# A fused transformer block on eight cores: both gates ahead of both ups, squares on ScalarE, and four small moves

## The chip, the cores and the metric

The kernel runs on all 8 cores of one Trainium2 chip, two dies of four cores. Each core works on 4 of 32 sequences, with the same program and weights, and no core talks to another. The metric is the device time of the slowest core, in microseconds (us). A core has TensorE (PE: matmuls; its weight loads are listed apart as PEld), VectorE (DVE), ScalarE (ACT), GpSimd (POOL) and SyncE (SP, which here issues the loads). PSUM is the memory that TensorE writes into, in eight banks.

## The reference

x has 32 sequences of 32 positions and 256 features. Two residual steps:

```python
x = x + attn(cond(x, cond_2048))          # two attentions of 16 heads of 16
x = x + ffn(cond2(x, cond_2048))          # a block with 16 heads of 128, then a quantised feed-forward
```

The first attention (`cond`) normalises its queries and keys, the second (`attn`) is causal and has biases. `cond2` is an attention and a feed-forward (256 to 1024 to 256, exact gelu), modulated by a condition. What the change touches most is the last step:

```python
def activation_quant(x):
    scale = 127.0 / jnp.clip(jnp.max(jnp.abs(x), axis=-1, keepdims=True), 1e-05, None)
    return jnp.clip(jnp.round(x * scale), -128, 127) / scale
def weight_quant(w):
    scale = 1.0 / jnp.clip(jnp.mean(jnp.abs(w)), 1e-05, None)
    return jnp.clip(jnp.round(w * scale), -1, 1) / scale
def bitlinear(x, w):
    return jnp.einsum('bsh,oh->bso', activation_quant(x), weight_quant(w))
x_norm = rmsnorm(x, norm_weight)
gate, up = jnp.split(bitlinear(x_norm, w_gate_up), 2, axis=-1)      # 704 columns each
return bitlinear(jnp.square(jax.nn.relu(gate)) * up, w_down)
```

## The kernel before

Each core holds its 4 sequences of 32 as one tile of 128 positions. Every engine has its own instruction list, written out by hand; nothing reorders them. An engine waits on counting semaphores (`wait_ge`), also for its own earlier results (on VectorE the counter `vector_steps`). All weights are loaded by SyncE's queue at the start, in one order, 18.6 MB a core. The stages follow each other:

- **First attention** (L321 to about L433 on TensorE). Scores come in two halves of the heads. ScalarE (L679 to L693) copies the queries, squares them, fills the values of four sequences into a block layout (`fill_values`, L668), makes the inverse root of the queries' sums (`inverse_root`, L655 and L657), and then the exponentials of both halves (L693). These wait for the scores times that root: the first half is multiplied on GpSimd (L293), the second on VectorE (L848). VectorE transposes each half (L853), TensorE multiplies with the values (L417).
- **Second attention.** The value projection `v_ps[1]` starts with a bias pass (L454, a matmul of one row), then come the scores, then two passes of weights (L459).
- **The head loop** (L573 to L590) goes over 4 groups of 4 heads. In pass g TensorE projects queries and keys of group g (L327), makes the weighted sums of group g-1 (`attend`, L537), projects values, makes the scores of group g (L527) and the output projection of group g-1 (`project_out`, L548). The scores of group g wait for VectorE's copy of the queries (`keep_q`, L931). VectorE also copies the weighted sums (`keep_a`, L969), makes the softmax (`soft_heads`, L942 to L960, the last being four transpositions), and quantises the gate and up weights in between (`quantise`, L996 to L1004).
- **Sizes of the quantised weights.** ScalarE sums the absolute values along rows; TensorE spreads the sums over the partitions by a matmul with ones (`sizes_spread`, L568); VectorE turns them into a scale (`unit`, L984 to L987). `sizes_spread(0)` and `unit(0)` (gate and up) stand in pass 2 of the loop, `sizes_spread(1)` and `unit(1)` (down) in pass 3, the last.
- **Feed-forward of `cond2`** (L597, L615) behind a layer norm. Eight blocks go through six banks (`HF_BANKS`).
- **Quantised feed-forward**, the tail. VectorE finds the largest of each row (L1063), joins it with the root from ScalarE (L781, L1067), scales and rounds x; TensorE transposes it and makes four blocks of 352 columns: gate first half, up first half, gate second half, up second half. Then relu, square, product, row maxima (L1102), the cap (L1105), scaling (L1112) and rounding (L1115) in two parts of 384 and 320 columns, transposition on TensorE (L634), a clip (L1118), the down matmuls (L640), and the result (L1123). Rounding is done by adding and taking away 12582912.0 (`ROUND`).

`keep_warm(n, b)` (L333) issues n matmuls of a zero tile whose results nobody uses. The functions that the change touches:

## Time and profile before

| | before |
|---|---|
| runs (us) | 93.09, 93.72, 93.61 |
| median | 93.61 us |
| the profiled execution | 92.63 us |
| its span, slowest core (core 5) | 90.7 us (89.9 to 90.7 over the cores) |
| busy share of the span | PE 90%, PEld 70%, DVE 63%, ACT 37%, POOL 18% |

The profiled execution is one more run, with its own time. The span goes from the first to the last instruction; the rest of its time lies around it. A matmul's end is modelled, and the time in which a result passes through the array is counted as busy, so the share of PE is too high. A row of the timeline gives the start, the busy time, engine, line, operation, tiles and how many instructions were merged, and in brackets the idle time of the engine before it with what ended it.

### The profile page before, as it was taken

How to read it: one execution, taken by the hardware profiler on the slowest of the kernel's cores; microseconds unless marked ns; L12 is line 12 of the kernel's file. 1: busy time of each engine (PE TensorE's matmuls, PEld its weight loads, DVE VectorE, ACT ScalarE, POOL GpSimd, SP SyncE). 2: the span in 40 equal slices, each digit the busy share in tenths (PEclk: the TensorE clock that was granted, in tenths of full speed). 3: DMA queues.
4: the chain of work that ended last, by engine and by line, in shares of the span. 5: the costliest groups of instructions: out<-in, count | busy, mean ns of one | idle time of the engine just before them, and what ended most of it. 6: DMA issues, size and time to landing. Idle time of an engine off the chain costs nothing.

```text
span 90.7 us, 2053 instructions; the slowest of 8 cores (89.9 to 90.7 us)
## 1 busy us (share of the span) xinstructions
PE 81.9 (90%) x807; PEld 63.5 (70%) x807; DVE 57.2 (63%) x157; ACT 33.2 (37%) x83; POOL 16.5 (18%) x43
## 2 busy tenths in 40 slices
PE   5999989889988899999999999999998999959670
PEld 1587868678856697697699769966883999525140
DVE  0675058613866743286287779998768963787970
ACT  5120558433430414359506540503007585306000
POOL 6686406802400032000000000000000740000000
PEclk9999999999999999999999999999999999999995
DMA  1989989999999999999999999930000000000002
GB/s 43 165 240 327 263 255 347 399 315 359 325 305 363 337 336 329 341 369 331 298 385 345 320 314 347 314 141 4 0 0 0 7 0 0 0 0 0 4 0 58
DMA packets 4043, 18.78 MB, mean 207 GB/s; under 512 B 577, under 2 KB 962, under 8 KB 2754
## 3 DMA queue, kind: packets, MB, share of 16 engines
q1 hardware_dynamic: 3890, 18.59, 63.3%
q8 instruction: 6, 0.10, 0.5%
q10 hardware_dynamic: 144, 0.07, 0.3%
q14 instruction: 3, 0.02, 0.1%
HBM read 18.52 MB, written 0.13 MB: 206 GB/s over the span
## 4 chain that ended last, share of the span: by engine, by line
PE 69%; DVE 17%; ACT 5%; issue 5%; DVEq 0%; POOL 0%; POOLq 0%
PE ps L327 30%; PE ps L548 6%; PE ps L333 5%; PE ps L597 4%; PE ps L615 4%; PE ps L537 3%; ACT vblk L668 3%; PE ps L502 2%; PE ps L527 2%; PE ps L417 2%; PE ps L399 2%; PE ps L557 1%; PE ps L474 1%; PE ps L355 1%; PE ps L459 1%
## 5 line engine op out<-in xcount | busy, mean ns | idle before, releaser
L327 PE MATMUL ps<-xmT,w_qkv_g 128*128 128x128 f32 x112 | 13.4, 278 | 0.0
L333 PE MATMUL ps<-warm 128*128 128x512 bf16 x41 | 12.0, 434 | 1.1 <-POOL warm L253 1.1
L327 PEld LDWEIGHTS ps<-xmT,w_qkv_g 128*128 128x128 f32 x112 | 12.8, 192 | 0.1
L333 PEld LDWEIGHTS ps<-warm 128*128 128x128 bf16 x41 | 4.3, 108 | 5.5 <-issue 1.4
L735 ACT ACTIVATE kh<-ps,pack 128x128 f32<-128x128 f32 x16 | 4.6, 368 | 9.2 <-PE ps L327 7.2
L327 PE MATMUL ps<-w_qkv_g,xmT 128*128 128x512 f32 x16 | 7.6, 599 | 0.0
L316 POOL TENSOR_TENSOR xc<-mod,rows 128x256 f32<-128x256 f32 x1 | 1.4, 1430 | 33.3 <-DVE mod L875 33.3
L327 PE MATMUL ps<-ada_w,cond_rep 128*128 128x256 f32 (+1 forms) x28 | 6.4, 357 | 0.0
L548 PE MATMUL ps<-w_out,aT 128*128 128x256 f32 x24 | 5.9, 388 | 0.0
L931 DVE TENSOR_TENSOR qh<-ps,pack 128x512 f32<-128x512 f32 x4 | 2.8, 690 | 4.3 <-PE ps L327 4.3
L548 PEld LDWEIGHTS ps<-w_out,aT 128*128 128x128 f32 x24 | 4.4, 190 | 1.0 <-issue 0.5
L960 DVE STREAM_TRANSPOSE hpT<-hpr 32x128 f32<-32x128 f32 x16 | 4.8, 303 | 0.3
L327 PEld LDWEIGHTS ps<-ada_w,cond_rep 128*128 128x128 f32 x28 | 4.6, 192 | 0.5
L742 ACT ACTIVATE vh<-ps 128x512 f32<-128x512 f32 x4 | 2.4, 597 | 5.4 <-PE ps L327 5.4
L537 PE MATMUL ps<-hpT,vh 128*128 128x128 f32 x32 | 4.2, 275 | 0.0
L327 PEld LDWEIGHTS ps<-w_qkv_g,xmT 128*128 128x128 f32 x16 | 2.7, 190 | 2.0 <-issue 1.9
L655 ACT ACTIVATE rstd<-mv,eps 128x1 f32<-128x1 f32 x2 | 0.6, 295 | 9.4 <-DVE mv L901 9.4
L537 PEld LDWEIGHTS ps<-hpT,vh 128*128 128x128 f32 x32 | 4.0, 192 | 0.1
L597 PE MATMUL ps<-xmT,w_ff 128*128 128x128 f32 x32 | 3.8, 277 | 0.2 <-DVE xmT L913 0.2
L597 PEld LDWEIGHTS ps<-xmT,w_ff 128*128 128x128 f32 x32 | 3.6, 192 | 0.4 <-issue 0.4
L615 PE MATMUL ps<-w_ff,w_qkv 128*128 128x128 f32 x32 | 3.7, 275 | 0.0
L615 PEld LDWEIGHTS ps<-w_ff,w_qkv 128*128 128x128 f32 x32 | 3.7, 192 | 0.0
(190 smaller groups left out, 156.0 us busy)
## 6 DMA issues: line engine op xcount, KB each, us to landing
w_qkv_g<-in_w_qkv SPq DMA_DIRECT2D x4, 1536.0 KB, 28.2
w_out<-in_w_out SPq DMA_DIRECT2D x2, 1024.0 KB, 33.1
w_ff<-in_w_ff SPq DMA_DIRECT2D x2, 1024.0 KB, 39.9
ada_w<-in_ada_w SPq DMA_DIRECT2D x3, 512.0 KB, 11.1
wgu<-in_w_gate_up SPq DMA_DIRECT2D x1, 1408.0 KB, 26.8
rows<-in_rows SPq DMA_DIRECT2D x1, 1152.0 KB, 14.0
wdn<-in_w_down SPq DMA_DIRECT2D x1, 768.0 KB, 34.1
w_emb<-in_w_emb SPq DMA_DIRECT2D x2, 256.0 KB, 3.6
```

What stands on the lines that cost most here:

```text
L327: last = mm(dst, w, m, start=(k == 0), stop=(k == len(pairs) - 1))
L333: mm(ps[:, b, :], warm[:, :], warm[:, :].unsqueeze(1).broadcast_to([P, 4, P]), start=True, stop=True)
L399: last = mm(sc_ps[seq, g, k * 2 * T:(k + 1) * 2 * T], qT[pair, k, seq], kT2[pair, k, b, :, :].rearrange("p r t -> p (r t)"), start=(l == 1 ...
L537: last = mm(aT_by(g, h), vh[g % 2][:, h * DH:(h + 1) * DH], hpT[:, h, :], start=True, stop=True)
L548: last = mm(y3_ps, aT[g % 2][:, h, :], w_out[:, n, :], start=(n == 0), stop=(n == H - HG - 1))
L597: return mm(hf_ps[m], w_ff1[:, k, m * P:(m + 1) * P], xmT[:, k, :], start=(k == 0), stop=(k == KD - 1))
L615: last = mm(y4_ps[c], hT[:, m, :], w_ff2[:, m, COLS[c]], start=(m == 0), stop=(m == KF - 1))
L668: f(vblk[l - 1][seq, :, b, 0:HD], heads(v_ps[l - 1][seq, :]), ACT.Copy).then_inc(sem(f"vblk_made{l}"), 1)
L735: last = f(kh[g % 2][:, h, :], kh_ps[g % 2][:, h * N:(h + 1) * N], ACT.Identity, bias=qkv_b[:, n:n + 1])
L742: f(vh[g % 2][:, :], vh_ps, ACT.Copy).then_inc(sem("vh_kept"), 1)
L931: V.tensor_tensor(qh[g % 2][:, :, :], qh_ps[g % 2].rearrange("p (h n) -> p h n", n=N), qkv_b[:, g * HG:(g + 1) * HG].unsqueeze(2).broadcas ...
L960: last = V.transpose(hpT[seq, :, seq], hpr[seq, :, :])
```

## The change

Line numbers move by 2 to 12. In the order of the program:

- GpSimd writes one more constant (`round_to`, L259 after) ahead of the masks. Several semaphores of constants are merged into one counter.
- First attention: two value fills instead of one stand ahead of the root of the query sums.
- Second attention: the first weight pass of the values takes the bias's place ahead of the scores; the bias pass stands behind them.
- `sizes_spread(1)` goes from pass 3 of the head loop to behind the matmuls of `gate2`, into a bank of its own; `unit(1)` goes to just ahead of the quantising of the down weights. The fourth feed-forward block, which uses that bank, waits for it.
- x's row maximum is taken in two halves, the first while TensorE makes the second half; the factor 1e-5 is folded into the root. One filler matmul fewer there.
- Tail: the four blocks come in the order gate, gate, up, up. The second relu is a maximum with 0 on VectorE, both squares are on ScalarE, each half has one product on VectorE. One maximum goes over 705 columns, the last of which holds the lower limit. The factor 1/127 is folded into the inverse, `ROUND` is added in the scaling, and the second part's scaling is on ScalarE. One filler fewer behind the blocks.

```diff
             G.memset(ones[:, :], 1.0).then_inc(sem("consts_set"), 1)
+            G.memset(round_to[:, :], ROUND).then_inc(sem("consts_set"), 1)
...
-            mm(v_ps[1], ones[0:1, :], b_v2[0:1, :], start=True, stop=False)
+            mm(v_ps[1], o2T[:, 0, :], w_qkv2[:, V1, 0, :], start=True, stop=False)
             pe.wait_ge(sem("qT_kept2"), 1)
             pe.wait_ge(sem("kT_kept2"), 2)
             scores(2)
-            for k in range(KD):
-                last = mm(v_ps[1], o2T[:, k, :], w_qkv2[:, V1, k, :], start=False, stop=(k == KD - 1))
-            last.then_inc(sem("v_made2"), 1)
+            loaded(pe, "in_b_v2")
+            mm(v_ps[1], ones[0:1, :], b_v2[0:1, :], start=False, stop=False)
+            mm(v_ps[1], o2T[:, 1, :], w_qkv2[:, V1, 1, :], start=False, stop=True).then_inc(sem("v_made2"), 1)
...
             for g in range(1, NG):
-                if g >= 2:
-                    sizes_spread(g - 2)
+                if g == 2:
+                    sizes_spread(0)
                 project_qk(g)
...
             ada(2, 2, 4).then_inc(sem("mod_made_gate2"), 1)
+            sizes_spread(1)
             keep_warm(6, 7)
...
             for m in range(KF):
+                if HF_BANKS[m % 6] == 3:
+                    pe.wait_ge(sem("wmean_made"), 2)
...
-            keep_warm(10, 7)
+            keep_warm(9, 7)
...
-            for c in (0, 2, 1, 3):
+            for c in range(4):
                 accumulate(gu_ps[c], [(xqT[:, k, :], wguq[:, k, c * FH:(c + 1) * FH]) for k in range(KD)]
                            ).then_inc(sem("gu_made"), 1)
-            keep_warm(13, 7)
+            keep_warm(12, 7)
...
-            fill_values(1, 0, 1)
+            fill_values(1, 0, 2)
             act.wait_ge(sem("qsum_made"), 1)
             inverse_root(qr[:, :], qsum_ps.rearrange("p g k r -> p (g k r)"), HD, eps6, "qr_made")
-            fill_values(1, 1, B)
+            fill_values(1, 2, B)
...
-            for j in range(2):
-                act.wait_ge(sem("gu_made"), 2 * j + 1)
-                f(rg[:, j * FH:(j + 1) * FH], gu_ps[j], ACT.Relu).then_inc(sem("relu_made"), 1)
-            act.wait_ge(sem("relu_made"), 2)
+            act.wait_ge(sem("gu_made"), 1)
+            f(rg[:, 0:FH], gu_ps[0], ACT.Relu).then_inc(sem("relu_made"), 1)
+            act.wait_ge(sem("relu_made"), 1)
+            f(rg[:, 0:FH], rg[:, 0:FH], ACT.Square).then_inc(sem("relu_squared"), 1)
+            act.wait_ge(sem("second_relu"), 1)
             f(rg[:, FH:F], rg[:, FH:F], ACT.Square).then_inc(sem("relu_squared"), 1)
+            act.wait_ge(sem("consts_set"), ROUND_SET)
+            act.wait_ge(sem("hinv_made"), 1)
+            f(hid[:, HB * P:F], hid[:, HB * P:F], ACT.Identity, bias=round_to[:, :], scale=q8[:, 3:4]).then_inc(sem("h_scaled1"), 1)
...
             for g in range(1, NG):
-                if g >= 2:
-                    unit(g - 2)
                 if g == 2:
+                    unit(0)
                     quantise(0, 0)
...
             keep_mod(slice(2 * ADA + D, 3 * ADA), gate2_ps, "_gate2")
+            unit(1)
             for step in range(3):
                 quantise(2, step)
...
                 mark("z_made", V.tensor_tensor(z[:, COLS[c]], xc[:, COLS[c]], nw[:, COLS[c]], ALU.mult).then_inc(sem("vector_steps"), 1))
+                dve.wait_ge(sem("vector_steps"), at["z_made"])
+                mark("zmax_made", V.tensor_reduce(hmax2[:, c:c + 1], z[:, COLS[c]], AX.X, ALU.max, apply_absolute_value=True).then_inc(sem("vector_steps"), 1))
...
-            mark("zmax_made", V.tensor_reduce(col[S_ZMAX], z[:, :], AX.X, ALU.max, apply_absolute_value=True).then_inc(sem("vector_steps"), 1))
...
-            mark("xmax_made", V.tensor_scalar(col[S_MAX], col[S_STD], 1e-5, col[S_ZMAX], ALU.mult, ALU.max).then_inc(sem("vector_steps"), 1))
+            mark("xmax_made", V.tensor_scalar(col[S_MAX], hmax2[:, 0:1], hmax2[:, 1:2], col[S_STD], ALU.max, ALU.max).then_inc(sem("vector_steps"), 1))
...
+            V.tensor_scalar(rg[:, second], gu_ps[1], 0.0, None, ALU.max).then_inc(sem("second_relu"), 1)
+            for j, half in enumerate((first, second)):
+                dve.wait_ge(sem("gu_made"), 3 + j)
+                dve.wait_ge(sem("relu_squared"), 1 + j)
+                mark(f"hid_made{j}", V.tensor_tensor(hid[:, half], gu_ps[2 + j], rg[:, half], ALU.mult).then_inc(sem("vector_steps"), 1))
...
+            mark("hmax_made", V.tensor_reduce(hmax2[:, 0:1], hid[:, 0:F + 1], AX.X, ALU.max, apply_absolute_value=True).then_inc(sem("vector_steps"), 1))
...
+            mark("hpart_made", V.tensor_scalar(col[S_MAX], hmax2[:, 0:1], 1.0 / 127.0, None, ALU.mult).then_inc(sem("vector_steps"), 1))
...
+            V.reciprocal(col[S_INV], col[S_MAX]).then_inc(sem("hinv_made"), 1)
...
+                if j == 0:
+                    mark("h_scaled0", V.tensor_scalar(hid[:, first:end], hid[:, first:end], col[S_INV], ROUND, ALU.mult, ALU.add
+                                                      ).then_inc(sem("vector_steps"), 1))
...
+                else:
+                    dve.wait_ge(sem("h_scaled1"), 1)
+                V.tensor_scalar(hq[:, first:end], hid[:, first:end], ROUND, None, ALU.subtract).then_inc(sem("hq_made"), 1)
```

ScalarE in the first attention, from the query copy to the exponentials, before (`qr` is the root, `vblk` the values, `pr` the exponentials):

```order
L679 ACTIVATE qT<-ps 128x256 [waits qT_made1]
L681 ACTIVATE qsq<-qT 128x256 [waits qT_kept1]
L668 ACTIVATE vblk<-ps 32x16x16 [waits vblk_zeroed,v_made1]
L655 ACTIVATE qr<-ps,eps 128x16 [waits qsum_made]
L657 ACTIVATE qr<-qr 128x16 [waits logs_made]
L668 ACTIVATE vblk<-ps 32x16x16 [waits vblk_zeroed,v_made1]
L668 ACTIVATE vblk<-ps 32x16x16 x2
L693 ACTIVATE pr<-sc 128x256 [waits scaled1_0]
```

and after:

```order
L687 ACTIVATE qT<-ps 128x256 [waits qT_made1]
L689 ACTIVATE qsq<-qT 128x256 [waits qT_kept1]
L676 ACTIVATE vblk<-ps 32x16x16 [waits vblk_zeroed,v_made1]
L676 ACTIVATE vblk<-ps 32x16x16
L663 ACTIVATE qr<-ps,eps 128x16 [waits qsum_made]
L665 ACTIVATE qr<-qr 128x16 [waits logs_made]
L676 ACTIVATE vblk<-ps 32x16x16 [waits vblk_zeroed,v_made1]
L676 ACTIVATE vblk<-ps 32x16x16
L701 ACTIVATE pr<-sc 128x256 [waits scaled1_0]
```

One fill has gone ahead of the root; two are left between it and the exponentials.

TensorE at the turn from pass 2 to pass 3 of the head loop, before (`aT` are the copied weighted sums, `wsum` the sums of the weights' sizes):

```order
L548 MATMUL ps<-w_out,aT 128x256 [waits aT_kept,in_w_out0]
L548 MATMUL ps<-w_out,aT 128x256 x3
L568 MATMUL ps<-wsum,ones 128x1 [waits vh_kept,wsum_made]
L327 MATMUL ps<-xmT,w_qkv_g 128x128 [waits qh_kept,kh_kept,in_w_qkv_g3]
L327 MATMUL ps<-xmT,w_qkv_g 128x128 x15
L537 MATMUL ps<-hpT,vh 128x128 [waits aT_kept,hpT_made,vh_kept]
```

and after:

```order
L550 MATMUL ps<-w_out,aT 128x256 [waits aT_kept,in_w_out0]
L550 MATMUL ps<-w_out,aT 128x256 x3
L330 MATMUL ps<-xmT,w_qkv_g 128x128 [waits qh_kept,kh_kept,in_w_qkv_g3]
L330 MATMUL ps<-xmT,w_qkv_g 128x128 x15
L539 MATMUL ps<-hpT,vh 128x128 [waits aT_kept,hpT_made,vh_kept]
```

The matmul with ones now stands behind the matmuls of `gate2`, ahead of six fillers.

VectorE in the tail, from the first block that it uses to the last rounding, before (`w_qkv` and `hid` share a tile, `w_qkv_g` holds the rounded result `hq`, `q` the one-column values):

```order
L1093 TENSOR_TENSOR w_qkv<-ps,w_qkv 128x352 [waits relu_made,gu_made]
L1095 TENSOR_TENSOR w_qkv<-w_qkv 128x352 [waits vector_steps]
L1098 TENSOR_TENSOR w_qkv<-ps,w_qkv 128x352 [waits relu_squared,gu_made]
L1102 TENSOR_REDUCE hmax<-w_qkv 128x1 [waits vector_steps] x2
L1105 TENSOR_SCALAR q<-hmax,q 128x1 [waits vector_steps]
L1107 RECIPROCAL q<-q 128x1 [waits vector_steps]
L1112 TENSOR_SCALAR w_qkv<-w_qkv,q 128x384 [waits vector_steps]
L1115 TENSOR_SCALAR w_qkv_g<-w_qkv 128x384 [waits vector_steps]
L1112 TENSOR_SCALAR w_qkv<-w_qkv,q 128x320
L1115 TENSOR_SCALAR w_qkv_g<-w_qkv 128x320 [waits vector_steps]
```

and after:

```order
L1104 TENSOR_SCALAR w_qkv<-ps 128x352 [waits gu_made]
L1108 TENSOR_TENSOR w_qkv<-ps,w_qkv 128x352 [waits relu_squared,gu_made] x2
L1112 TENSOR_REDUCE hmax<-w_qkv 128x1 [waits vector_steps]
L1114 TENSOR_SCALAR q<-hmax 128x1 [waits vector_steps]
L1116 RECIPROCAL q<-q 128x1 [waits vector_steps]
L1122 TENSOR_SCALAR w_qkv<-w_qkv,q 128x384 [waits hinv_made]
L1127 TENSOR_SCALAR w_qkv_g<-w_qkv 128x384 [waits vector_steps]
L1127 TENSOR_SCALAR w_qkv_g<-w_qkv 128x320 [waits h_scaled1]
```

One product has become the relu, two maxima are one, and the second scaling is gone to ScalarE, for which the last rounding waits.

## Rows read from the trace of the kernel before

**Rows 1.** Timeline of core 5, first attention: start, busy us, engine, line.

```profile
13.73 0.27 ACT L655 ACTIVATE qr<-ps,eps 128x16 f32<-128x16 f32 x1 [1.00 <-PE ps L373]
...
14.28 1.21 ACT L668 ACTIVATE vblk<-ps 32x256 f32<-32x256 f32 x3
...
14.40 0.62 POOL L293 TENSOR_TENSOR sc<-sc,qr 128x256 f32<-128x256 f32 x1 [3.67 <-ACT qr L657]
...
15.20 0.50 DVE L848 TENSOR_TENSOR sc<-sc,qr 128x256 f32<-128x256 f32 x1
15.52 0.72 ACT L693 ACTIVATE pr<-sc 128x256 f32<-128x256 f32 x2
...
15.97 0.77 DVE L853 STREAM_TRANSPOSE pT<-pr 128x256 f32<-128x256 f32 x2 [0.26 <-ACT pr L693]
...
16.56 0.68 PE L417 MATMUL ps<-vblk,pT 128*32 128x68 f32 x32 [0.29 <-DVE pT L853]
```

**Rows 2.** Timeline of core 5, third pass of the head loop and the norm behind it.

```profile
53.10 1.99 PE L548 MATMUL ps<-w_out,aT 128*128 128x256 f32 x8
...
55.07 3.82 PE L327 MATMUL ps<-xmT,w_qkv_g 128*128 128x128 f32 x32
...
56.38 0.16 DVE L984 TENSOR_SCALAR wstat<-ps 128x1 f32<-128x1 f32 x1
...
56.77 0.95 DVE L996 TENSOR_SCALAR wgu<-wgu,wstat 128x1408 f32<-128x1408 f32 x1
...
59.13 0.68 DVE L931 TENSOR_TENSOR qh<-ps,pack 128x512 f32<-128x512 f32 x1
...
59.91 0.46 PE L527 MATMUL ps<-kh,qh 128*32 128x32 f32 x32
...
62.12 1.89 PE L548 MATMUL ps<-w_out,aT 128*128 128x256 f32 x8
...
62.29 1.25 DVE L960 STREAM_TRANSPOSE hpT<-hpr 32x128 f32<-32x128 f32 x4
...
63.85 1.05 PE L537 MATMUL ps<-hpT,vh 128*128 128x128 f32 x8
...
69.41 0.59 PE L480 MATMUL ps<-ident,xmod 128*128 128x128 f32 x2 [0.16 <-DVE xmod L908]
```

**Rows 3.** Timeline of core 5, the row maximum of x and ScalarE's root.

```profile
78.61 0.42 DVE L1063 TENSOR_REDUCE q<-w_emb 128x1 f32<-128x256 f32 x1
78.72 0.29 ACT L781 ACTIVATE q<-q 128x1 f32<-128x1 f32 x1
```

**Rows 4.** Timeline of core 5, the tail from the first relu on.

```profile
81.56 1.06 ACT L784 ACTIVATE w_qkv<-ps 128x352 f32<-128x352 f32 x2 [2.55 <-PE ps L327]
...
82.13 0.53 DVE L1093 TENSOR_TENSOR w_qkv<-ps,w_qkv 128x352 f32<-128x352 f32 x1 [0.64 <-PE ps L327]
...
82.65 0.50 ACT L786 ACTIVATE w_qkv<-w_qkv 128x352 f32<-128x352 f32 x1
...
83.69 0.94 DVE L1102 TENSOR_REDUCE hmax<-w_qkv 128x1 f32<-128x352 f32 x2
84.67 0.27 DVE L1105 TENSOR_SCALAR q<-hmax,q 128x1 f32<-128x1 f32 x1
...
85.91 0.38 DVE L1112 TENSOR_SCALAR w_qkv<-w_qkv,q 128x320 f32<-128x320 f32 x1
...
86.14 0.33 PE L634 MATMUL ps<-identb,w_qkv_g 128*128 128x128 bf16 x3 [0.91 <-DVE w_qkv_g L1115]
86.32 0.33 DVE L1115 TENSOR_SCALAR w_qkv_g<-w_qkv 128x320 bf16<-128x320 f32 x1
...
86.97 1.04 PE L640 MATMUL ps<-w_qkv_g 128*128 128x128 bf16 x12
87.08 0.36 DVE L1118 TENSOR_SCALAR w_qkv_g<-ps 128x384 bf16<-128x384 bf16 x1 [0.17 <-PE ps L634]
```

**Rows 5.** Stretch of core 5: length, PE, PEld, DVE, ACT, POOL, granted clock, DMA.

```profile
88.00:88.50 0.50, 0.01 (x1) 0.00 (x0) 0.50 (x2) 0.00 (x0) 0.00 (x0) 0.77 0.00 0
```

More of the change, by code:

```diff
@@ L38 @@
 NEG = -1e30
+LEAST = 1e-5
+WARM_SET, EPS_SET, ONES_SET, ROUND_SET = 1, 3, 4, 5
 VW = HD + 1
@@ L184, in build @@
         y3_last = [bank(1, cols=P), bank(2, cols=P)]
-        wsum_ps = bank(5, cols=3)
+        wsum_ps = [bank(5, cols=2), bank(3, cols=1)]
         def aT_by(g, h):
@@ L280, in _ @@
                     pool.wait_ge(sem("vblk_set"), l * B + b + 1)
-            G.memset(causalb[:, :], 0.0).then_inc(sem("causal_zeroed"), 1)
-            pool.wait_ge(sem("causal_zeroed"), 1)
+            G.memset(causalb[:, :], 0.0).then_inc(sem("draft_made"), 1)
+            pool.wait_ge(sem("draft_made"), 2)
             for b in range(B):
@@ L565, in sizes_spread @@
                 pe.wait_ge(sem("wsum_made"), (2, 3)[j])
-                pe.wait_ge(sem("vh_kept"), 2 + j)
+                if j == 0:
+                    pe.wait_ge(sem("vh_kept"), 2)
+                else:
+                    pe.wait_ge(sem("qh_kept"), NG)
                 cols = (slice(0, 2), slice(2, 3))[j]
-                mm(wsum_ps[:, cols], ones[:, :], wsum[:, cols], start=True, stop=True).then_inc(sem("wsum_spread"), 1)
+                mm(wsum_ps[j], ones[:, :], wsum[:, cols], start=True, stop=True).then_inc(sem("wsum_spread"), 1)
             feature_major(1)
@@ L1087, in _ @@
             dve.wait_ge(sem("vector_steps"), at["cube_inv"])
-            mark("least_made", V.tensor_scalar(col[S_LEAST], col[S_LEAST], 1e-5, None, ALU.mult).then_inc(sem("vector_steps"), 1))
+            mark("least_made", V.tensor_scalar(hid[:, F:F + 1], col[S_LEAST], 1e-5, None, ALU.mult).then_inc(sem("vector_steps"), 1))
             first, second = slice(0, FH), slice(FH, F)
             dve.wait_ge(sem("gu_made"), 2)
-            dve.wait_ge(sem("relu_made"), 1)
-            mark("up_gated", V.tensor_tensor(hid[:, first], gu_ps[2], rg[:, first], ALU.mult).then_inc(sem("vector_steps"), 1))
@@ L1094, in _ @@
-            dve.wait_ge(sem("vector_steps"), at["up_gated"])
-            mark("hid_made0", V.tensor_tensor(hid[:, first], hid[:, first], rg[:, first], ALU.mult).then_inc(sem("vector_steps"), 1))
-            dve.wait_ge(sem("gu_made"), 4)
-            dve.wait_ge(sem("relu_squared"), 1)
-            mark("hid_made1", V.tensor_tensor(hid[:, second], gu_ps[3], rg[:, second], ALU.mult).then_inc(sem("vector_steps"), 1))
-            for j in range(2):
-                half = slice(j * FH, (j + 1) * FH)
-                dve.wait_ge(sem("vector_steps"), at[f"hid_made{j}"])
-                mark(f"hmax_made{j}", V.tensor_reduce(hmax2[:, j:j + 1], hid[:, half], AX.X, ALU.max, apply_absolute_value=True).then_inc(sem("vector_steps"), 1))
@@ L1103, in _ @@
-            dve.wait_ge(sem("vector_steps"), at["hmax_made1"])
-            dve.wait_ge(sem("vector_steps"), at["least_made"])
-            mark("hcap_made", V.tensor_scalar(col[S_MAX], hmax2[:, 0:1], hmax2[:, 1:2], col[S_LEAST], ALU.max, ALU.max).then_inc(sem("vector_steps"), 1))
-            dve.wait_ge(sem("vector_steps"), at["hcap_made"])
-            mark("hinv_made", V.reciprocal(col[S_INV], col[S_MAX]).then_inc(sem("vector_steps"), 1))
-            dve.wait_ge(sem("vector_steps"), at["hinv_made"])
+            V.tensor_scalar(rg[:, second], gu_ps[1], 0.0, None, ALU.max).then_inc(sem("second_relu"), 1)
@@ L1110, in _ @@
+            dve.wait_ge(sem("vector_steps"), at["hmax_made"])
+            mark("hpart_made", V.tensor_scalar(col[S_MAX], hmax2[:, 0:1], 1.0 / 127.0, None, ALU.mult).then_inc(sem("vector_steps"), 1))
+            dve.wait_ge(sem("vector_steps"), at["hpart_made"])
+            V.reciprocal(col[S_INV], col[S_MAX]).then_inc(sem("hinv_made"), 1)
+            dve.wait_ge(sem("hinv_made"), 1)
             HALVES = ((0, HB * P, 0, HB), (HB * P, F, HB, KB))
             for j, (first, end, _, _) in enumerate(HALVES):
-                mark(f"h_scaled{j}", V.tensor_scalar(hid[:, first:end], hid[:, first:end], col[S_INV], 127.0, ALU.mult, ALU.mult
-                                                     ).then_inc(sem("vector_steps"), 1))
@@ L1114, in _ @@
-                dve.wait_ge(sem("vector_steps"), at[f"h_scaled{j}"])
-                V.tensor_scalar(hq[:, first:end], hid[:, first:end], ROUND, ROUND, ALU.add, ALU.subtract).then_inc(sem("hq_made"), 1)
+                if j == 0:
+                    mark("h_scaled0", V.tensor_scalar(hid[:, first:end], hid[:, first:end], col[S_INV], ROUND, ALU.mult, ALU.add
+                                                      ).then_inc(sem("vector_steps"), 1))
+                    dve.wait_ge(sem("vector_steps"), at["h_scaled0"])
+                else:
+                    dve.wait_ge(sem("h_scaled1"), 1)
```

48 lines of the change are left out of this document (24 added, 24 removed).

## The prediction

> **What bounds the kernel now.** I read the chain of waits first, to see which engine the end hangs on, then the timeline at the places that the diff touches. In the head loop (31 to 64 us) TensorE runs nearly without a pause; only there does a removed TensorE instruction count as such. In the third pass VectorE is late once: TensorE has finished the second group's weighted sum, yet its scores start at 59.91, 0.10 after VectorE's query copy ends at 59.13 + 0.68 = 59.81 [rows 2]. In the first attention ScalarE is late: its first exponential starts at 15.52, though its input from GpSimd is there at 14.40 + 0.62 = 15.02 [rows 1]. From the feed-forward's last products to the end VectorE is the chain, with single hops to ScalarE and TensorE; the products, maxima and scalings of the quantised feed-forward follow each other there [rows 4]. All eight cores show these places alike. So the sum has three terms: first attention, third pass, tail.
>
> **First attention: 0.12 us gained.** ScalarE idles 1.00 us before the root of the query sums (13.73) and then makes three value fills in 1.21 us, 0.40 each, ahead of the exponentials [rows 1]. One fill moves into that idle time, which hides it; without it the root, and all that follows, would be 0.40 late. The first exponential can then start at 14.28 + 0.80 = 15.08, just behind GpSimd's product, 0.44 earlier. Not all of it arrives. The second exponential needs VectorE's product, which ends at 15.20 + 0.50 = 15.70 whatever ScalarE does; with a hop of 0.03, an exponential of 0.42 (15.52 to 0.03 before 15.97) and another hop its transposition starts at 16.18. TensorE's first half started 0.59 after the first transposition (15.97 to 16.56); the second half, 0.34 of the row's 0.68, so starts at 16.77 and ends at 17.11. Before, TensorE ended at 17.24, because its first half had started late. Gain 0.12 to 0.13, I take 0.12; bounds 0 and 0.44, the whole shift.
>
> **The v bias behind the scores, and the constants: nothing.** One 256-column pass leaves the place ahead of the scores and another of 256 columns takes it; behind the scores it is the reverse. TensorE waits there for ScalarE's query copy both times. The fifth constant on GpSimd lies in front of masks that nobody waits for in the first microseconds. I take 0 for both, 0.05 either way.
>
> **Third pass: 0.37 us gained.** Two things leave it. TensorE loses the spreading of the down weights' size: from eight projection matmuls to the next group takes 55.07 - 53.10 = 1.97 us with it, and 63.85 - 62.12 = 1.73 in the fourth pass, which has none [rows 2]; 0.24 us. VectorE loses the three small instructions of `unit(1)`, from 56.38 to 56.77, 0.39 us. The query copy can start 0.39 earlier, at 58.74. Its input, the end of the projection, comes 0.24 earlier, and that too is just in time. So the scores start at 59.52 instead of 59.91. Behind them TensorE runs on without a break to the last weighted sum (63.85), which then starts 0.39 earlier if the probabilities are there. Their four transpositions ended at 62.29 + 1.25 = 63.54, 0.31 ahead; VectorE's softmax only moves by the 0.24 of TensorE, since the copy of the weighted sums stands between, so they end at 63.30, and TensorE is due at 63.46. I take 0.37. The lower bound is 0.12, half of TensorE's part and nothing of VectorE's; the upper is 0.39.
>
> What is moved has to be paid behind the loop. The spreading, 0.24, now stands between the gate matmuls and six filler matmuls, and behind the fillers TensorE waits 0.16 for the normalised rows (69.41) [rows 2]. The row counts the last filler's passage through the array, some 0.2 us more, as busy, so I take 0; without that cover 0.08. `unit(1)` delays the three passes over the down weights by 0.39, and behind them VectorE waits for TensorE's next product anyway; the fourth block of the feed-forward waits for `unit(1)` too, but TensorE works on three blocks first. I take 0 for both; without these covers 0.39.
>
> **The quantised x: nothing.** The maximum of 256 columns takes 0.42 and ends at 79.03. Half of it is now done early, beside TensorE, and the rest ends some 0.13 earlier. But the same instruction waits for ScalarE's root, which lands at 78.72 + 0.29 = 79.01 [rows 3]. Gain 0.02 at most; a second column operand costs about as much. Bounds 0.05 gained, 0.08 lost.
>
> **Tail: 0.43 us gained.** I go by the clock of the trace; the start of the first relu, 81.56, doesn't change [rows 4]. ScalarE: relu 0.47 (half of 1.06, less the wait between), square 0.50, square 0.50, with hops of 0.03 (82.62 to 82.65): they end at 82.03, 82.56 and 83.09. VectorE's relu of the second gate starts between 81.6 and 82.13, when that block had been used before, and takes the 0.53 of the product of the same width; so it ends between 82.13 and 82.66, and ScalarE is free for the second square at 82.56: a delay of 0 to 0.13, and I take none. The second product then runs from 83.12 to 83.65. One maximum over 705 columns: two over 352 take 0.94, one instruction's fixed part (0.16, from a one-column row [rows 2]) less is 0.78, so 0.87 between the two; it ends at 84.55, instead of 83.69 + 0.94 = 84.63. The cap had three column operands, 0.27, and becomes a multiplication of one column by a constant, 0.16, so it ends at 84.74 instead of 84.94. The reciprocal, unchanged, is ready 0.20 us earlier than before.
>
> Behind it VectorE loses the scaling of the second half, 86.32 - 85.91 = 0.41, to ScalarE. VectorE's rounding of the second half takes its place at 85.91 - 0.20 = 85.71 and ends at 86.04 instead of 86.65. ScalarE has from 84.98 to 85.68 for its 320 columns, 0.70 us; the square of 352 takes 0.50, and even with a whole one-column instruction added for the two column operands (0.29 [rows 3]) the rounding is only 0.09 late, which the next step hides. By the Trainium skill, ScalarE: Activation LUTs, What ACT_TABLE_LOAD costs, each column operand adds about 93 ns; an estimate from that page's figures is 0.64 us for this instruction, and the sum would be the same; no row of before has it.
>
> Not all 0.61 of the rounding arrives. The first transpositions come 0.20 earlier and end at 86.14 + 0.33 - 0.20 = 86.27; their clip (0.36 as the second's) ends at 86.66, the second clip by 87.02 instead of 87.44. TensorE's first six down matmuls start some 0.06 behind the first clip, at 86.72, and take some 0.34 (an estimate: the row's 1.04 for twelve holds a wait and the array's passage), so the second six start at 87.06 instead of 0.05 after 87.44. Gain 0.43. Bounds: 0.20 (only the first step) and 0.61 (the whole rounding). The two fillers that go cost nothing while TensorE waits behind them, 0.91 us before the first transpositions.
>
> **The sum.** 0.12 + 0.37 + 0.43 = 0.92 us. The profiled execution took 92.63 us, 90.7 of it span; it would take 91.71. The three runs shown are longer, 93.09 to 93.72, and their median, 93.61, lies 0.98 above the profile. Nothing in the change bears on what lies around the span, so I take the gain from the median: 92.69 us, 1.0% less. The runs scatter by 0.3 us either way, and 1% is about what a measurement of this kernel can tell from no change.
>
> **Rivals.** First, smaller: ScalarE becomes the bound of the tail, and VectorE's copies keep the third pass. Relu and two squares are now one chain on ScalarE, and a square of 0.6 instead of 0.5 would cost 0.2; with 0.24 in the third pass the gain is 0.12 + 0.24 + 0.23 = 0.59, and the time 93.0. For it: three dependent steps on one engine where two engines shared them. Against: the square's own row, 0.50, is no longer than VectorE's product, 0.53. The Trainium skill speaks against this part of the change: ScalarE: Activation LUTs, Rules for kernel authors, gives relu and products to VectorE; the row of the square does not bear that out for this width and these fp32 operands.
>
> Second, larger: in the first attention the full 0.44 arrives, if the second transposition overlaps the first as closely as before, and in the third pass 0.39. With the maximum at 0.78 the gain is 0.92 + 0.32 + 0.02 + 0.09 = 1.35, and the time 92.3. Against it stands VectorE's product at 15.70.
>
> Third, slower: TensorE's clock falls before the last matmuls. In the trace it falls between 88.0 and 88.5, behind the last one, from 2.4 to 1.2 GHz (granted 0.77 there, a mix of both [rows 5]), after a stretch in which TensorE mostly waited. With one filler fewer behind the blocks that stretch begins earlier, and the fall with it. If it falls before the transpositions, these (0.33 twice) and the down matmuls (1.04) take up to twice as long: 1.7 us, less 0.92 is 0.78 lost, 94.4 us. It decides from 86 us on; a fall after 87.4 costs nothing. That a quiet array loses its clock is what the Trainium skill says too (TensorE: Matmul & The Clock Gate, What's actually happening), and the trace agrees. Against it: the whole tail moves forward by up to 0.92, so the matmuls too come earlier.
>
> **How the numbers follow.** Forecast 0.62, smaller 0.17, larger 0.15, slower 0.06. The range goes from 92.0, the larger case with part of the scatter, to 93.4, the smaller with the scatter; the slower case and the edges are left out. The 1% line lies at 92.67, in the middle of the forecast: half of it (0.31) and all of the larger case lie beyond, 0.46; half of the slower case is over 1% slower, 0.03; the rest, 0.51, is within 1%.
>
> **What would show it.** After the change the first exponential should start at GpSimd's product, with TensorE's output matmuls 0.12 earlier; the third pass should show no VectorE wait before the scores; the maximum should be ready at the old time of ScalarE's root; the reciprocal should come some 3.4 us after the first gate block instead of 3.6, and VectorE's second rounding should follow its first at once. A wait of VectorE for ScalarE at the second product or the second rounding would show the first rival, a granted clock of 0.5 before the last matmul the third. What would make me wrong is a place where TensorE or VectorE waits that did not wait before.

## The result, and the profile after

| | before | after |
|---|---|---|
| median of 22 runs each, in turns on one chip | 93.57 us | 92.84 us |
| ratio | | 0.9944 (0.9917 to 0.9970, 95%) |
| the profiled execution | 92.63 us | 92.10 us |
| its span, slowest core | 90.7 us | 90.0 us (89.2 to 90.0) |

The ratio is worth 0.52 us (0.28 to 0.78) of 93.57: faster, by about half a per cent. The forecast was 92.69 us. Some runs, of either kernel, were over 1.5% above the fastest, in later series with a die's cores at a lower granted clock; such runs and such cores are left out of the ratios, stretches and mean spans here and below, so a ratio can differ from that of the medians.

Spans scatter from core to core, since the first scores start anywhere from 11.6 to 13.2 us, as the first loads land. The stretches behind that are steady: on cores that wait for no load they agree within 0.02 us. So I cut every core at six marks, and read the change from the stretches, as medians over the eight cores. A: from the first scores of the first attention to its softmax's inverse (VectorE's reciprocal). B: from there to the second attention's. C: from the weighted sums issued in pass 2 to those in pass 3. D: from there to the last ones. E: from the feed-forward to the first of the four gate and up blocks. F: from there to the first result. What lies between (second inverse to pass 1 14.59, pass 1 to 2 8.72, last weighted sums to feed-forward 6.36) is the same in all kernels on cores that wait for no load. Between pass 1 and 2 some cores do wait for weights: four cores in the trace before, by 0.11 to 0.51, and one in the trace after, by 0.30. The sum goes from the first scores to the first result and leaves these waits out.

| kernel | A | B | C | D | E | F | sum |
|---|---|---|---|---|---|---|---|
| before | 4.65 | 9.29 | 8.72 | 5.13 | 10.86 | 6.88 | 75.20 |
| after | 4.55 | 9.32 | 8.50 | 4.99 | 10.91 | 6.47 | 74.41 |
| tail_only | 4.66 | 9.29 | 8.72 | 5.13 | 10.85 | 6.48 | 74.80 |
| move_only | 4.65 | 9.29 | 8.50 | 4.99 | 10.86 | 6.88 | 74.84 |
| half_unit | 4.66 | 9.29 | 8.72 | 4.98 | 10.85 | 6.88 | 75.05 |
| best | 4.55 | 9.29 | 8.50 | 4.99 | 10.79 | 6.47 | 74.26 |

So the chain became 0.79 us shorter: 0.10 in A, 0.36 in C and D, 0.41 in F, less 0.03 in B and 0.05 in E.

The timeline of core 0 after the change, at the places of [rows 1]:

```profile
14.10 0.27 ACT L663 ACTIVATE qr<-ps,eps 128x16 f32<-128x16 f32 x1 [0.58 <-PE ps L376]
...
14.64 0.80 ACT L676 ACTIVATE vblk<-ps 32x256 f32<-32x256 f32 x2
...
14.76 0.62 POOL L296 TENSOR_TENSOR sc<-sc,qr 128x256 f32<-128x256 f32 x1 [3.88 <-ACT qr L665]
...
15.47 0.42 ACT L701 ACTIVATE pr<-sc 128x256 f32<-128x256 f32 x1
15.57 0.50 DVE L860 TENSOR_TENSOR sc<-sc,qr 128x256 f32<-128x256 f32 x1
...
16.11 0.42 ACT L701 ACTIVATE pr<-sc 128x256 f32<-128x256 f32 x1 [0.22 <-DVE sc L860]
...
16.57 0.93 PE L420 MATMUL ps<-vblk,pT 128*32 128x68 f32 x32
```

ScalarE is ahead now: its first exponential starts 0.09 behind GpSimd's product (14.76 + 0.62), its second waits 0.22 for VectorE's. Counted from the first scores of the core (13.01 here, 12.65 on core 5 before), TensorE starts earlier, 3.56 instead of 3.91 later, and takes longer, 0.93 instead of 0.68, since its second half waits for the second transposition.

The third pass, as in [rows 2]:

```profile
53.29 1.99 PE L550 MATMUL ps<-w_out,aT 128*128 128x256 f32 x8
...
55.12 3.73 PE L330 MATMUL ps<-xmT,w_qkv_g 128*128 128x128 f32 x32
...
56.57 0.95 DVE L1008 TENSOR_SCALAR wgu<-wgu,wstat 128x1408 f32<-128x1408 f32 x1
...
58.70 1.06 PE L539 MATMUL ps<-hpT,vh 128*128 128x128 f32 x8
58.95 0.69 DVE L943 TENSOR_TENSOR qh<-ps,pack 128x512 f32<-128x512 f32 x1
59.74 0.46 PE L529 MATMUL ps<-kh,qh 128*32 128x32 f32 x32
```

From the projections L550 to the scores it is 6.45 us instead of 6.81. The scores still start 0.10 behind VectorE's query copy.

The tail, as in [rows 4]:

```profile
81.45 0.46 ACT L791 ACTIVATE w_qkv<-ps 128x352 f32<-128x352 f32 x1 [2.61 <-PE ps L330]
81.75 0.52 DVE L1104 TENSOR_SCALAR w_qkv<-ps 128x352 f32<-128x352 f32 x1 [0.37 <-PE ps L330]
81.94 0.50 ACT L793 ACTIVATE w_qkv<-w_qkv 128x352 f32<-128x352 f32 x1
...
82.35 0.48 ACT L795 ACTIVATE w_qkv<-w_qkv 128x352 f32<-128x352 f32 x1
82.54 0.95 DVE L1108 TENSOR_TENSOR w_qkv<-ps,w_qkv 128x352 f32<-128x352 f32 x2 [0.27 <-ACT w_qkv L793]
83.58 0.89 DVE L1112 TENSOR_REDUCE hmax<-w_qkv 128x1 f32<-128x705 f32 x1
84.51 0.15 DVE L1114 TENSOR_SCALAR q<-hmax 128x1 f32<-128x1 f32 x1
84.69 0.16 DVE L1116 RECIPROCAL q<-q 128x1 f32<-128x1 f32 x1
...
84.95 0.65 ACT L798 ACTIVATE w_qkv<-w_qkv,round_to,q 128x320 f32<-128x320 f32 x1 [2.13 <-DVE q L1116]
85.35 0.62 DVE L1127 TENSOR_SCALAR w_qkv_g<-w_qkv 128x384 bf16<-128x384 f32 x2
85.85 0.51 PE L642 MATMUL ps<-identb,w_qkv_g 128*128 128x128 bf16 x6 [0.96 <-DVE w_qkv_g L1127]
```

Two rows of the tail before, on core 5, the last product and the reciprocal:

```profile
83.25 0.53 DVE L1098 TENSOR_TENSOR w_qkv<-ps,w_qkv 128x352 f32<-128x352 f32 x1
...
84.97 0.17 DVE L1107 RECIPROCAL q<-q 128x1 f32<-128x1 f32 x1
```

The reciprocal comes 84.69 - 81.45 = 3.24 after the first relu; before it was 84.97 - 81.56 = 3.41 ([rows 4] has the relu). The roundings follow each other at once. VectorE waits 0.27 for ScalarE, but at the first product, not at the second.

### The profile page after: what moved, and what is told of

Read it like the earlier page. It is cut to its first block and busy times, and to the rows that moved or that the text cites. A ratio compares the mean times of both kernels' runs of the same rounds, so it can differ in the third digit from the quotient of the medians.

```text
span 90.0 us, 2049 instructions; the slowest of 8 cores (89.2 to 90.0 us)
## 1 busy us (share of the span) xinstructions
PE 80.8 (90%) x805; PEld 62.0 (69%) x805; DVE 56.2 (62%) x156; ACT 33.8 (38%) x84; POOL 15.8 (18%) x44
## 5 line engine op out<-in xcount | busy, mean ns | idle before, releaser
L336 PE MATMUL ps<-warm 128*128 128x512 bf16 x39 | 11.1, 424 | 1.1 <-POOL eps L257 1.1
L319 POOL TENSOR_TENSOR xc<-mod,rows 128x256 f32<-128x256 f32 x1 | 0.7, 722 | 32.9 <-DVE mod L887 32.9
L550 PE MATMUL ps<-w_out,aT 128*128 128x256 f32 x24 | 5.9, 388 | 0.0
L550 PEld LDWEIGHTS ps<-w_out,aT 128*128 128x128 f32 x24 | 4.4, 190 | 1.0 <-issue 0.5
## 6 DMA issues: line engine op xcount, KB each, us to landing
rows<-in_rows SPq DMA_DIRECT2D x1, 1152.0 KB, 13.2
```

Of the source, the lines that this page charges most:

```text
L336: mm(ps[:, b, :], warm[:, :], warm[:, :].unsqueeze(1).broadcast_to([P, 4, P]), start=True, stop=True)
L550: last = mm(y3_ps, aT[g % 2][:, h, :], w_out[:, n, :], start=(n == 0), stop=(n == H - HG - 1))
```

## The experiments

For the ratios, each kernel ran in turns with the kernel before. The spans named below are means over these runs.

**One part alone.** `tail_only` is the kernel before with the new tail. The constant for ScalarE's scaling is written behind the masks there:

```diff
+            G.memset(round_to[:, :], ROUND).then_inc(sem("masks_made"), 1)
...
-            for c in (0, 2, 1, 3):
+            for c in range(4):
```

> The kernel before with the tail of the change alone (block order, relu on VectorE, squares on ScalarE, one maximum, second scaling on ScalarE; the constant for it is written behind the masks). My theory, that the tail's 0.41 us (6.88 to 6.47 from the transposition of the quantised x to the first result) is its own and is not paid for elsewhere: that stretch falls to 6.47 (6.42 to 6.52), all others stay, ratio 0.9956. Rival, that the tail gains only by what comes ahead of it (two halves of the maximum, the folded limit): 6.68 or more, ratio above 0.998.

F fell to 6.48 and nothing else moved; ratio 0.997 (0.9927 to 1.0014). The tail's gain is its own.

`move_only` moves the down weights' size, as in the change:

```diff
             ada(2, 2, 4).then_inc(sem("mod_made_gate2"), 1)
+            sizes_spread(1)
```

> The kernel before with the spreading matmul and the three small VectorE instructions of the down weights' size moved behind the head loop, alone. My theory: the stretch from the weighted sums of pass 2 to those behind pass 3 falls from 13.85 to 13.49 us, the stretches behind it (last weighted sums to feed-forward 6.36, feed-forward to the transposition of x 10.86) stay, ratio 0.9961. Rival, that the moved instructions are paid for behind the loop: 10.86 becomes 10.95 to 11.25 and the ratio 0.998 to 1.0.

C + D fell by 0.36, to 13.49, E stayed at 10.86; ratio 0.9977 (0.9944 to 1.001). What is moved costs nothing behind the loop.

`half_unit` leaves the spreading and the instruction that reads it in pass 3:

```diff
                     V.tensor_scalar(wstat[:, 1:2], wsum_ps[:, 2:3], 1.0 / (F * D), 1e-5, ALU.mult, ALU.max).then_inc(sem("wmean_made"), 1)
+            def unit_rest(j):
                 dve.wait_ge(sem("wmean_made"), j + 1)
...
+            unit_rest(1)
             for step in range(3):
                 quantise(2, step)
```

> The kernel before with the reciprocal and the 1/127 of the down weights' size moved behind the loop; the spreading matmul and the one VectorE instruction that reads it stay in pass 3. If VectorE's queue sets the third pass (my theory), its query copy starts 0.20 us earlier and the stretch of 13.85 us falls by 0.15 to 0.20. If TensorE's own list sets it (rival), the projections end as late as before and the stretch falls by 0 to 0.05.

C + D fell by 0.15, all of it in D; ratio 1.0005 (0.9957 to 1.0052). None of these three ratios is clear of 1: what these kernels show, they show by the stretches. VectorE does set the third pass. The timeline of core 0 of this kernel:

```profile
52.96 1.99 PE L548 MATMUL ps<-w_out,aT 128*128 128x256 f32 x8
...
56.44 0.96 DVE L997 TENSOR_SCALAR wgu<-wgu,wstat 128x1408 f32<-128x1408 f32 x1
...
58.35 0.53 DVE L1005 TENSOR_SCALAR w_qkv_g<-w_qkv_g 128x1408 bf16<-128x1408 bf16 x1
58.59 1.06 PE L537 MATMUL ps<-hpT,vh 128*128 128x128 f32 x8
58.85 0.69 DVE L931 TENSOR_TENSOR qh<-ps,pack 128x512 f32<-128x512 f32 x1
59.64 0.46 PE L527 MATMUL ps<-kh,qh 128*32 128x32 f32 x32
```

The row of L537 in the trace before, core 5:

```profile
58.72 1.06 PE L537 MATMUL ps<-hpT,vh 128*128 128x128 f32 x8
```

I count from L548, the output projection ahead of the third pass. VectorE's quantising starts 56.44 - 52.96 = 3.48 behind it, 0.19 earlier than before (56.77 - 53.10 = 3.67, [rows 2]). The query copy comes only 0.14 earlier, at 5.89 instead of 6.03. L537 is the next matmul behind the projections, so its start shows when the copy's input is done. It starts at the same place, 5.63 (58.59 - 52.96) against 5.62 before (58.72 - 53.10). The copy starts 0.26 behind it here and 0.25 behind it after the change, but 0.41 behind it before. So behind VectorE's queue the projections are late next. The whole move takes the spreading out of their way as well, and the copy comes at 5.66 (58.95 - 53.29, L550 being L548 there).

**The value fill** has no run of its own. Of the moved work it alone lies in A, beside one more constant, and A is 4.55 in the kernels that have it and 4.65 to 4.66 in those that lack it.

**The two losses.** In the changed kernel the last value pass of the second attention comes later, and ScalarE's first fill waits for it (core 0):

```profile
24.59 0.37 ACT L676 ACTIVATE vblk<-ps 32x256 f32<-32x256 f32 x1 [0.24 <-PE ps L462]
```

x's limit, the larger of the row maximum and the root, was an instruction with one column operand (core 5 before):

```profile
79.12 0.21 DVE L1067 TENSOR_SCALAR q<-q 128x1 f32<-128x1 f32 x1
```

`best` undoes both in the changed kernel:

```diff
-            mm(v_ps[1], o2T[:, 0, :], w_qkv2[:, V1, 0, :], start=True, stop=False)
+            mm(v_ps[1], ones[0:1, :], b_v2[0:1, :], start=True, stop=False)
...
-            f(q8[:, 0:1], q8[:, 0:1], ACT.Sqrt, bias=q8[:, 9:10], scale=LEAST ** 2 / D).then_inc(sem("std3_made"), 1)
+            f(hmax2[:, 2:3], q8[:, 0:1], ACT.Sqrt, bias=q8[:, 9:10], scale=LEAST ** 2 / D).then_inc(sem("std3_made"), 1)
...
-            mark("xmax_made", V.tensor_scalar(col[S_MAX], hmax2[:, 0:1], hmax2[:, 1:2], col[S_STD], ALU.max, ALU.max).then_inc(sem("vector_steps"), 1))
+            mark("xmax_made", V.tensor_reduce(col[S_MAX], hmax2[:, 0:3], AX.X, ALU.max, apply_absolute_value=True).then_inc(sem("vector_steps"), 1))
```

> The changed kernel with the bias pass of the second attention's values put back ahead of the scores, and x's limit taken as one maximum over three neighbouring columns (the root is written beside the two row maxima) instead of an instruction with two column operands. Theory, that both places lose a little in the change: the stretch between the two inverse roots falls from 9.32 to 9.29 us, that from the feed-forward to the transposition of x from 10.91 to 10.79, 0.15 us in all, ratio to the kernel before 0.993 (the changed kernel 0.9944). Rival, that these 0.03 and 0.05 are scatter between runs: both stretches stay at 9.32 and 10.91.

B went back to 9.29, E fell to 10.79; ratio 0.9932 (0.9901 to 0.9963). x's limit, first after the change (core 0), then in `best` (core 5):

```profile
78.95 0.27 DVE L1079 TENSOR_SCALAR q<-hmax,q 128x1 f32<-128x1 f32 x1 [0.22 <-ACT q L789]
```

```profile
78.96 0.16 DVE L1081 TENSOR_REDUCE q<-hmax 128x1 f32<-128x3 f32 x1 [0.22 <-ACT hmax L790]
```

The one-column instruction takes 0.27 with two column operands, where it took 0.21 with one; a maximum over three neighbouring columns takes 0.16. In both, VectorE idles 0.22 for ScalarE's root, so the early half of the maximum brought nothing.

**Inside the tail.** The next four kernels ran once each; F agrees over the eight cores of each within 0.01. `products_back` restores the order and the products of before:

```diff
-            for c in range(4):
+            for c in (0, 2, 1, 3):
...
-            V.tensor_scalar(rg[:, second], gu_ps[1], 0.0, None, ALU.max).then_inc(sem("second_relu"), 1)
...
+            mark("up_gated", V.tensor_tensor(hid[:, first], gu_ps[2], rg[:, first], ALU.mult).then_inc(sem("vector_steps"), 1))
```

> The changed kernel with the block order gate, up, gate, up, both relus and one square on ScalarE and three products on VectorE, as before the change; the one maximum over 705 columns, the folded 1/127 and ScalarE's scaling stay. The maxima start 2.13 us after the first relu in both traces, so my theory now is that this part, the one the change is named for, brings nothing: the stretch from the first block's matmul to the first result stays at 6.47 (6.44 to 6.52). The forecast's reckoning (second product 0.03 earlier) says the same within 0.03. Rival, that the new order is what lets the tail shrink: 6.70 to 6.88.

F was 6.64: my theory fell. The new products (their order, the relu on VectorE and the square on ScalarE together) bring 0.17. On core 0:

```profile
81.57 1.06 ACT L792 ACTIVATE w_qkv<-ps 128x352 f32<-128x352 f32 x2 [2.61 <-PE ps L330]
...
83.26 0.52 DVE L1109 TENSOR_TENSOR w_qkv<-ps,w_qkv 128x352 f32<-128x352 f32 x1
83.88 0.89 DVE L1113 TENSOR_REDUCE hmax<-w_qkv 128x1 f32<-128x705 f32 x1
84.80 0.15 DVE L1115 TENSOR_SCALAR q<-hmax 128x1 f32<-128x1 f32 x1
84.98 0.16 DVE L1117 RECIPROCAL q<-q 128x1 f32<-128x1 f32 x1
```

With the old products the reciprocal comes 3.41 after the relu, exactly as before, although the one maximum and the short cap are in. The one maximum starts 0.10 after the last product ends; in [rows 4] the first of two started at 83.69, while that product still ran (to 83.25 + 0.53 = 83.78).

`two_max` is the counterpart, the new products with two maxima and the old cap:

```diff
-            mark("hmax_made", V.tensor_reduce(hmax2[:, 0:1], hid[:, 0:F + 1], AX.X, ALU.max, apply_absolute_value=True).then_inc(sem("vector_steps"), 1))
+            for j in range(2):
...
+            mark("hpart_made", V.tensor_scalar(col[S_MAX], hmax2[:, 0:1], hmax2[:, 1:2], col[S_LEAST], ALU.max, ALU.max).then_inc(sem("vector_steps"), 1))
```

> The changed kernel with two maxima over 352 columns and the three-operand cap of before in place of the one maximum and the product with 1/127 (that factor is left out here, so the values are rounded more coarsely). Theory from the kernel with the old product order (its reciprocal came 3.41 us after the first relu, as before the change): the single maximum must wait for the last product to end, the first of two needs not, and so it is worth only 0.03 to 0.05; reciprocal 3.24 to 3.30 after the first relu, stretch from the first block's matmul to the first result 6.47 to 6.53. The forecast gave the maximum and the cap 0.20 of the tail: 6.60 to 6.67.

F was 6.47, as after the change; on core 0 the reciprocal again came 3.24 after the relu:

```profile
81.35 0.46 ACT L791 ACTIVATE w_qkv<-ps 128x352 f32<-128x352 f32 x1 [2.61 <-PE ps L330]
...
82.44 0.95 DVE L1108 TENSOR_TENSOR w_qkv<-ps,w_qkv 128x352 f32<-128x352 f32 x2 [0.27 <-ACT w_qkv L793]
83.32 0.93 DVE L1112 TENSOR_REDUCE hmax<-w_qkv 128x1 f32<-128x352 f32 x2
84.28 0.27 DVE L1115 TENSOR_SCALAR q<-hmax,q 128x1 f32<-128x1 f32 x1
84.59 0.16 DVE L1117 RECIPROCAL q<-q 128x1 f32<-128x1 f32 x1
```

From the start of the maximum to the reciprocal it is 1.27 here (84.59 - 83.32) and 1.11 with the one maximum and the short cap (84.69 - 83.58). But that maximum starts 2.13 behind the first relu, and the first of two 1.97. The 0.16 saved is the 0.16 lost at the start.

`relu_act` keeps the order and does both relus on ScalarE:

```diff
-            act.wait_ge(sem("second_relu"), 1)
+            act.wait_ge(sem("gu_made"), 2)
+            f(rg[:, FH:F], gu_ps[1], ACT.Relu).then_inc(sem("relu_made"), 1)
```

> The changed kernel with both relus on ScalarE (relu, square, relu, square), the block order gate, gate, up, up kept. Theory, that the order helps only because the relu on VectorE runs beside ScalarE's: the second product waits for ScalarE and comes 0.45 later, stretch from the first block's matmul to the first result 6.85 to 6.97. Rival, that VectorE and ScalarE have slack there: up to 6.60.

F was 6.91, 0.44 more than after the change and 0.27 more than with the old products (6.64). So the new order with both relus and both squares on ScalarE loses: it is the second relu on VectorE, beside ScalarE's work, that makes it pay.

`scale_back` gives the second scaling to VectorE again:

```diff
-            f(hid[:, HB * P:F], hid[:, HB * P:F], ACT.Identity, bias=round_to[:, :], scale=q8[:, 3:4]).then_inc(sem("h_scaled1"), 1)
...
+                mark(f"h_scaled{j}", V.tensor_scalar(hid[:, first:end], hid[:, first:end], col[S_INV], ROUND, ALU.mult, ALU.add
```

> The changed kernel with the second scaling on VectorE again. Theory, that it lies on VectorE's chain and that ScalarE hides it: the stretch from the first block's matmul to the first result rises from 6.47 to 6.71 (6.66 to 6.88; what the tail gained beyond the 0.17 up to the reciprocal is 0.24, the instruction itself with its hop 0.41). Rival, that the second rounding is not on the path and the gain is all from the shorter way to the reciprocal: 6.47 to 6.55.

F was 6.72: the scaling on ScalarE is worth 0.25, and with the products' 0.17 that is the tail.

**The clock.** `no_fillers`:

```diff
-            keep_warm(12, 7)
```

> The changed kernel without the twelve filler matmuls behind the four blocks. My third rival said that TensorE's clock falls after a stretch in which it mostly waits. If that is a matter of the fillers, the granted clock is below 1.0 before the transpositions of the last rounding, and these and the down matmuls take up to twice as long, up to 1.4 us (0.51 and 0.84 now) on the stretch of 6.47. If 3.5 us without work do not bring the clock down, the stretch stays at 6.47 to 6.50.

F rose to 6.66 to 7.09, median 7.08, in the one run. Stretches of core 4 (columns as in [rows 5]) and its last matmuls:

```profile
82.00:83.00 1.00, 0.09 (x1) 0.00 (x0) 0.73 (x3) 0.61 (x2) 0.00 (x0) 1.00 0.00 0
...
84.00:85.00 1.00, 0.00 (x0) 0.00 (x0) 0.90 (x4) 0.26 (x1) 0.00 (x0) 0.97 0.03 8
85.00:86.00 1.00, 0.36 (x4) 0.39 (x5) 0.72 (x3) 0.39 (x1) 0.00 (x0) 0.50 0.00 0
```

```profile
85.64 0.80 PE L641 MATMUL ps<-identb,w_qkv_g 128*128 128x128 bf16 x6 [3.55 <-DVE w_qkv_g L1126]
86.57 1.46 PE L647 MATMUL ps<-w_qkv_g 128*128 128x128 bf16 x12
```

TensorE stood idle for 3.55 us, and the clock fell from 2.4 to 1.2 GHz (granted 0.50) ahead of the transpositions, which took 0.80 instead of 0.51, and the down matmuls 1.46 instead of 0.84. So it went on five cores, with F at 7.08 to 7.09. On the other three TensorE idled as long, but the transpositions still took 0.51 and the clock fell only at their end or later; F was 6.66, 6.77 and 6.93. In the changed kernel, with twelve fillers, the granted clock of core 0 holds at 1.00 to the end of the last matmul:

```profile
87.00:88.00 1.00, 0.48 (x9) 0.30 (x6) 0.61 (x3) 0.00 (x0) 0.00 (x0) 1.00 0.00 0
...
89.00:90.00 1.00, 0.00 (x0) 0.00 (x0) 0.00 (x0) 0.00 (x0) 0.00 (x0) 0.78 0.20 57
```

**Where the slowest core waits.** The mean span over the cores was 90.53 to 90.58 us before, in three series of runs, and 89.86 after, 0.7 less; the slowest core's fell only by 0.5, from 91.19 to 91.29 down to 90.71. (The three series are those of the experiments, on three chips; the 22 runs before have times alone.) In `best`, three cores waited at the start of pass 2 for the weights of group 2; here core 4 (in brackets the wait):

```profile
46.77 3.84 PE L330 MATMUL ps<-xmT,w_qkv_g 128*128 128x128 f32 x32 [1.14 <-DMA w_qkv_g<-in_w_qkv]
```

`loads_late` is `best` with 512 KB of loads moved behind these weights:

```diff
-            ("in_rows", rows[:, :], a["rows"]),
+            ("in_rows", rows[:, 0:7 * D], a["rows"][:, 0:7 * D]),
...
+            ("in_rows_late", rows[:, 7 * D:NR], a["rows"][:, 7 * D:NR]),
+            ("in_ada2_late", ada_w[:, 2, :, D:ADA], a["ada_w"][2][:, :, D:ADA]),
             ("in_w_ff1", w_ff1[:, :, :], a["w_ff1"]),
```

> The version with the bias pass and x's limit mended, and 512 KB of its loads (the weights and bias rows that only the second gate and the last norm read) moved from ahead of the head loop's weights to behind them. Theory, that a part of the gain is lost where a core waits for the weights of group 2 (0.4 to 1.2 us on three of eight cores in that version, 0.2 to 0.4 before the change): no core waits there, the stretch from the weighted sums of pass 1 to pass 2 is 8.72 us on all eight, ratio 0.987 to 0.991. Rival, that these weights come late for a reason other than the bytes ahead of them: the waits stay, ratio 0.993 as without the move.

The stretch is 8.72 on all eight cores; ratio 0.9905 (0.9873 to 0.9936). But D grew, to as much as 5.10, on four cores. Core 7:

```profile
56.95 1.99 POOL L320 TENSOR_SCALAR nw<-rows 128x256 f32<-128x256 f32 x1 [19.09 <-DMA rows<-in_rows]
57.73 0.97 DVE L1018 TENSOR_SCALAR w_qkv_g<-wgu 128x1408 bf16<-128x1408 f32 x1
58.73 0.59 DVE L1022 TENSOR_SCALAR w_qkv_g<-w_qkv_g 128x1408 bf16<-128x1408 bf16 x1
```

GpSimd's copy of the norm weights had moved with its load into pass 3, and on these four cores it ran beside VectorE's quantising. `final` moves it on:

```diff
             loaded(pool, "in_rows_late")
-            G.tensor_scalar(nw[:, :], norm_w, 1.0, None, ALU.mult).then_inc(sem("nw_kept"), 1)
             pool.wait_ge(sem("mod_kept_gate2"), 1)
+            G.tensor_scalar(nw[:, :], norm_w, 1.0, None, ALU.mult).then_inc(sem("nw_kept"), 1)
```

> The version with the late loads, and GpSimd's copy of the norm weights moved behind the second gate's bias (it had run beside VectorE's quantising in pass 3 and made that 0.1 us longer on five cores). Theory: the stretch from the weighted sums of pass 2 to the last ones goes back from 4.98 to 5.10 to 4.99 us on all cores, first scores to result 74.27 us, ratio 0.987 to 0.992. Rival, that something else in the moved loads disturbs the third pass: 5.0 to 5.1 stays.

D is 4.98 to 4.99 again on the six cores that count, the sum 74.26. The ratio, 0.9865 (0.9803 to 0.9928), rests on two runs, 92.02 and 92.06 us. `loads_late_b` is the kernel before with the late loads:

> The kernel before with the late loads alone. If a wait for the weights of group 2 hides only what is gained ahead of it (theory), this kernel loses the waits of 0.1 to 0.5 us and stays at 75.2 us from first scores to result on all cores; ratio 0.996 to 0.999, and what is between it and the version with the whole change and the late loads is the full 0.94 us of the stages, a ratio of about 0.99 between the two. Rival, that the late loads are worth most of the 0.9905 by themselves: ratio 0.993 or less.

Its stretches are those of before, sum 75.18, with no waits; ratio 0.9964 (0.9923 to 1.0005). Its mean span, 90.53, is that of before, 90.57; the slowest core's fell from 91.29 to 90.97. So the late loads do not shorten the chain. That they even the cores out fits these numbers, but the ratio is not clear of 1.

## Why the prediction was right, point by point

The time came out 0.15 us above the forecast, and the range of 92.0 to 93.4 held it. By the stretches 0.79 us of 0.92 were gained. By the ratio it is 0.52 (0.28 to 0.78), and 0.92 lies outside of that: the step "I take the gain from the median" supposed that the slowest core gains what the chain gains.

- **First attention, 0.12: measured 0.10.** The second half hangs on VectorE's product, as forecast, for which ScalarE waits 0.22, and so the larger rival (0.44) did not come.
- **v bias, 0: measured -0.03.** The price was looked for on TensorE alone. The scores start 0.09 earlier, but the last value pass comes later against them, and ScalarE's fill waits for it, 0.24. `best` gets it back.
- **Third pass, 0.37: measured 0.36.** `half_unit` bears out the two limits that the step named: VectorE's queue first, and the projections "just in time" behind it. The sign named for it, no VectorE wait before the scores, did not come: they still start 0.10 behind the query copy, only earlier. The covers behind the loop held: E did not grow in `move_only`.
- **Quantised x, 0: measured -0.05,** inside the bounds. The root came no earlier, and the second column operand costs 0.06.
- **Tail, 0.43: measured 0.41.** The size held, one step did not: "One maximum over 705 columns: two over 352 take 0.94, one instruction's fixed part (...) less is 0.78". I gave the maximum and the cap 0.20 up to the reciprocal. They bring 0.00, because the one maximum reads both products and started 0.09 behind the end of the last one, while the first of two had started 0.09 ahead of it. The 0.17 is the products': the forecast set their end, 83.65, against the first maximum's old start, 83.69, and not against their own old end, 83.78, and so saw no gain there. That 0.17 came where 0.20 was forecast is luck. Behind the reciprocal 0.25 came, of 0.23 forecast. ScalarE's scaling took 0.65. The estimate from the Trainium skill (ScalarE: Activation LUTs, What ACT_TABLE_LOAD costs) was 0.64, and the trace agrees.
- **The rivals.** ScalarE did make VectorE wait, 0.27 at the first product, but that cost nothing against the forecast: the second product ended 2.04 behind the first relu (82.54 + 0.95 - 81.45), where the forecast had 2.09 (83.65 - 81.56). With the relu back on ScalarE, `relu_act` lost 0.44 us. The Trainium skill's rule that relu belongs on VectorE (ScalarE: Activation LUTs, Rules for kernel authors) agrees with that, though not for a shorter instruction: the relu took 0.52 on VectorE and 0.46 on ScalarE, and what gains is that the two run side by side. For the squares, 0.48 to 0.50 on ScalarE beside products of 0.53 on VectorE [rows 4], no run bears the rule out. The slower rival's mechanism is real, as `no_fillers` shows, but the twelve fillers prevent it. Its price on the stretch was 0.61 (7.08 less 6.47), where I had 1.7.

Why the slowest core gained 0.52 and not the chain's 0.79 is open. The scatter of the first loads and the waits for group 2's weights are candidates. No run shows how much is theirs: the intervals of `best`, which waits, and of `loads_late`, which doesn't, overlap.
